# A fused attention and top-2 expert kernel: slots transposed three tiles ahead, packed expert numbers, longer memsets behind scatters

## The edit

Four things are changed.

1. **Transposes.** With AHEAD = 3 the loop's step j transposes slot j + 3 and VectorE takes its parts; in step 0 slots 2 and 3 are done together. The buffers of parts grow from three to four (NXS).
2. **Experts' numbers.** VectorE multiplies the numbers with powers of 16 and adds them in sixes (`weighted`, `words`) ahead of the copy to `erow`, which makes eight words of 47 numbers. TensorE, ScalarE and VectorE each load the eight words once (`words_on`) and take a tile's number out of its word by a division and a remainder (`expert_of`) on the engine's sequencer. TensorE's load and its waits for the second weights stand ahead of attend(14), its first addresses right behind it.
3. **Memset.** The one behind a scatter of results is 128x480; the one behind the last of them goes, as does one ahead of the scatters of rows.
4. **Around the loop's start.** The two idle matmuls go; the weight parts of experts 0 to 4 are dealt out differently over the last tiles of attention (HIGH, LOW), with the low part of expert 2 behind attended(14).

The diff, with most of its context cut:

```diff
@@ -31,7 +31,7 @@
     TOP = 8
-    assert D == P and HID == NCH * P and E <= P
+    assert D == P and HID == NCH * P and E <= 16
     ROW = D + 2
@@ -39,9 +39,15 @@
     NW = E // WG
-    NHB, NYB, NXS, NPB = 3, 6, 3, 4
+    NHB, NYB, NXS, NPB = 3, 6, 4, 4
+    AHEAD = 3
     XG = [0, 2, 4, 8, 12, 24, 36, TILES]
     IDS = 12
+    IN_WORD = 6
+    WORDS = TILE_COLS // IN_WORD
+    assert WORDS * IN_WORD == TILE_COLS
     NYL = 8
@@ -50,7 +56,6 @@
     FIRST = 4
-    KEEP_WARM = 2
     WARM_UP = 7
     ACT_TILES = [(0,), (0, 1), (0, 1), (0, 1)]
@@ -131,6 +136,9 @@
         sent_of = sb("sent_of", [P, 2, NYB], F32)
+        sixteens = sb("sixteens", [P, IN_WORD], F32)
+        weighted = sb("weighted", [P, WORDS, IN_WORD], F32)
+        words = sb("words", [P, WORDS], I32)
         second = sb("second", [P, TILE_COLS], I32)
...
         sumsq = sb("sumsq", [P, E], F32)
@@ -146,7 +154,7 @@
         rinv = sb("rinv", [P, NT], F32)
-        tick = sb("tick", [P, 2, 352], F32)
+        tick = sb("tick", [P, 2, 480], F32)
         loaded = sb("loaded", [P, 1], F32)
@@ -254,6 +262,7 @@
         erow_done = sem("erow_done")
+        words_done = sem("words_done")
         gap_done = sem("gap_done")
...
         gates_done = sem("gates_done")
@@ -300,6 +309,16 @@
+        def words_on(engine):
+            _, got = nc.values_load_multi_w_load_instructions(
+                words[0:1, :], engines=[engine], min_val=0, max_val=16 ** IN_WORD - 1,
+                skip_runtime_bounds_check_because="sums of numbers below 16")
+            return got
+        def expert_of(got, j):
+            return got[j // IN_WORD] // 16 ** (j % IN_WORD) % 16
         def groups_until(t):
@@ -309,8 +328,8 @@
         SQUARES = {0: (0,), 1: (1,), 2: (2,), 3: (3, 4), 4: (5, 6), 5: (7, 8), 6: (9, 10, 11), 7: (12, 13, 14, 15)}
-        HIGH = {12: (0,), 13: (1, 2), 14: (3, 4)}
-        LOW = {13: (0,), 14: (1, 2)}
+        HIGH = {12: (0, 1), 13: (2,), 14: (3, 4)}
+        LOW = {13: (0, 1)}
...
         LOW_LATE = {j: (j + 3,) for j in range(E - 3)}
@@ -434,7 +453,6 @@
             normalise(1)
-            step(pool.memset(tick[:, 0, :], 0.0))
...
             for g in range(NG):
@@ -456,7 +474,8 @@
                     pool.wait_ge(room_made, j - 1)
-                pool.memset(tick[:, j % 2, :], 0.0).then_inc(room_made, 1)
+                if j < TILES - 1:
+                    pool.memset(tick[:, j % 2, :], 0.0).then_inc(room_made, 1)
...
         def _(act):
@@ -567,17 +586,12 @@
-            act.wait_ge(erow_done, 1)
+            act.wait_ge(words_done, 1)
             act.wait_ge(tables_done, 1)
-            ids = {}
+            got = words_on(mybir.EngineType.Activation)
             for j in range(TILES):
-                if j % IDS == 0:
-                    z = min(j + IDS, TILES)
-                    _, got = nc.values_load_multi_w_load_instructions(
-                        erow[0:1, j:z], engines=[mybir.EngineType.Activation], min_val=0, max_val=E - 1,
-                        skip_runtime_bounds_check_because="the numbers of experts are clamped")
-                    ids.update(zip(range(j, z), got))
-                bias_of = [b1t[:, bass.ds(ids[j], 1), c:c + 1].rearrange("p a c -> p (a c)") for c in range(NCH)]
+                e = act.snap(expert_of(got, j), min_val=0, max_val=E - 1)
+                bias_of = [b1t[:, bass.ds(e, 1), c:c + 1].rearrange("p a c -> p (a c)") for c in range(NCH)]
                 for b in bias_of:
...
                 act.wait_ge(l1_done, j + 1)
@@ -678,6 +692,8 @@
+            for n in range(IN_WORD):
+                dve.memset(sixteens[:, n:n + 1], float(16 ** n))
             moments(0)
...
             normalise(0)
@@ -744,6 +760,10 @@
                 dve.wait_ge(erow_made, 1)
+                step(dve.tensor_tensor(weighted[:, :, :], pO[1][:, 0:TILE_COLS].rearrange("p (w n) -> p w n", n=IN_WORD),
+                                       sixteens[:, None, :].broadcast_to([P, WORDS, IN_WORD]), ALU.mult))
+                with nc.allow_low_precision(reason="whole numbers below 2 to the 24"):
+                    dve.tensor_reduce(words[:, :], weighted[:, :, :], AX.X, ALU.add).then_inc(words_done, 1)
                 dve.tensor_copy(erow[:, 0:2 * TILE_COLS], pO[1][:, 0:2 * TILE_COLS]).then_inc(erow_done, 1)
             def gaps():
@@ -845,6 +865,7 @@
             attended(NT - 2)
+            low(2)
...
                 here = slice(XG[n], XG[n + 1])
@@ -861,17 +882,10 @@
-            ids = {}
             def y_of(j):
-                if j % IDS == 0:
-                    z = min(j + IDS, TILES)
-                    _, got = nc.values_load_multi_w_load_instructions(
-                        erow[0:1, j:z], engines=[mybir.EngineType.DVE], min_val=0, max_val=E - 1,
-                        skip_runtime_bounds_check_because="the numbers of experts are clamped")
-                    ids.update(zip(range(j, z), got))
-                factor = unscale[:, bass.ds(ids[j], 1)]
-                bias = b2t[:, bass.ds(ids[j], 1), :].rearrange("p a d -> p (a d)")
+                e = dve.snap(expert_of(got, j), min_val=0, max_val=E - 1)
+                factor = unscale[:, bass.ds(e, 1)]
+                bias = b2t[:, bass.ds(e, 1), :].rearrange("p a d -> p (a d)")
                 dve.lower_ap(factor)
...
                 dve.wait_ge(l2_done, j + 1)
@@ -891,13 +905,15 @@
             dve.wait_ge(erow_done, 1)
+            dve.wait_ge(words_done, 1)
             dve.wait_ge(tables_done, 1)
+            got = words_on(mybir.EngineType.DVE)
             dve.wait_ge(b2_in, 16)
...
             for j in range(TILES):
-                if j + 2 < TILES:
-                    slot_parts(j + 2)
+                for i in range(j + AHEAD if j else 2, min(j + AHEAD + 1, TILES)):
+                    slot_parts(i)
                 if j >= 2:
...
                 if j + 1 in XG[1:-1]:
@@ -1115,14 +1131,6 @@
-            def load_ids(j):
-                if j % IDS == 0:
-                    z = min(j + IDS, TILES)
-                    _, got = nc.values_load_multi_w_load_instructions(
-                        erow[0:1, j:z], engines=[mybir.EngineType.PE], min_val=0, max_val=E - 1,
-                        skip_runtime_bounds_check_because="the numbers of experts are clamped")
-                    ids.update(zip(range(j, z), got))
             def slot_transpose(j):
...
                     n = XG.index(j)
@@ -1145,7 +1153,7 @@
                 if j < TILES:
-                    load_ids(j)
+                    ids[j] = pe.snap(expert_of(got, j), min_val=0, max_val=E - 1)
                     for c in range(NCH):
...
                             pe.lower_ap(w, for_matmul_weights=True)
@@ -1181,27 +1189,26 @@
+            for n in range(NW):
+                pe.wait_ge(w2_in[n], 16)
+            pe.wait_ge(words_done, 1)
+            got = words_on(mybir.EngineType.PE)
             attend(NT - 2)
+            addresses(0)
...
             weigh(NT - 1, 0, FIRST)
-            pe.wait_ge(exp_done, NT)
-            keep_busy(KEEP_WARM)
             slot_transpose(0)
...
             weigh(NT - 1, FIRST, TB).then_inc(o_done, 1)
-            for n in range(NW):
-                pe.wait_ge(w2_in[n], 16)
-            addresses(0)
             for j in range(TILES):
...
                     result(j - 2)
-                if j + 2 < TILES:
-                    slot_transpose(j + 2)
+                for i in range(j + AHEAD if j else 2, min(j + AHEAD + 1, TILES)):
+                    slot_transpose(i)
                 addresses(j + 1)
...
             addresses(TILES + 1)
```

## The program it belongs to

```python
def attn(xn):
    k = einsum('bsi,oi->bso', xn, Wk) + bk      # q and v alike
    scores = where(causal, einsum('bqd,bkd->bqk', q, k) * d ** (-0.5), -inf)
    return einsum('bqk,bkd->bqd', softmax(scores), v)

def ffn(xn):
    probs = softmax(einsum('bsd,de->bse', xn, Wr) + br)        # 16 experts
    topv, topi = top_k(probs, 2)
    gate = sum(one_hot(topi, 16) * topv[..., None], axis=-2)
    h = relu(einsum('bsd,edh->bseh', xn, W1) + b1)             # 128 to 512
    y = einsum('bseh,ehm->bsem', h, W2) + b2                   # 512 to 128
    return einsum('bse,bsem->bsm', gate, y)

out = x + attn(layernorm(x)) + ffn(layernorm(x))
```

## Where the time went without the edit

| | |
|---|---|
| median of 3 runs | 174.63 us (174.34 to 175.57) |
| the profiled execution | 173.69 us, of which span 171.9 us |
| TensorE busy | 149.3 us, 87% |
| GpSimd busy | 114.7 us, 67% |
| ScalarE busy | 112.8 us, 66% |
| VectorE busy | 109.5 us, 64% |
| granted TensorE clock | full in all 40 slices |
| chain that ended last | PE 70%, DVE 10%, issue 5%, DMA 4%, ACT 4%, POOL 3% |

### Its profile

How to read it: one execution, slowest core, us unless ns; L and a number is a source line. 1 busy time by engine, 2 the same in 40 slices (tenths; PEclk the granted TensorE clock), 3 DMA queues, 4 the chain that set the end, 5 groups by cost and what they waited for, 6 DMA issues and landing times.

```text
span 171.9 us, 4903 instructions
## 1 busy us (share of the span) xinstructions
PE 149.3 (87%) x1392; PEld 130.6 (76%) x1392; DVE 109.5 (64%) x437; ACT 112.8 (66%) x335; POOL 114.7 (67%) x196
## 2 busy tenths in 40 slices
PE   5788989997599997899797999799999999989561
PEld 5655645776477687799696899799998899979450
DVE  1799757966866686579669677666535344434573
ACT  3587979888565675299597675887687576457000
POOL 7425888888888881008595578598687866876930
PEclk9999999999999999999999999999999999999999
DMA  4659999954115722535555411001010001010894
GB/s 137 157 216 408 407 409 410 301 151 190 51 47 163 147 64 57 112 85 129 118 123 121 117 47 49 18 3 43 32 35 30 29 18 37 23 43 18 296 308 128
DMA packets 24649, 22.69 MB, mean 132 GB/s; under 512 B 5649, under 2 KB 18331, under 8 KB 24496
## 3 DMA queue, kind: packets, MB, share of 16 engines
q1 hardware_dynamic: 22096, 18.14, 35.1%
q0 software_dynamic: 2528, 4.24, 7.1%
HBM read 16.02 MB, written 7.32 MB: 136 GB/s over the span
## 4 chain that ended last, share of the span: by engine, by line
PE 70%; DVE 10%; issue 5%; DMA 4%; ACT 4%; POOL 3%; DVEq 1%; SPq 1%; POOLq 0%
PE pOO L1180 23%; PE pOO L1081 8%; PE pS L1048 8%; PE pS L1167 7%; PE pS L1169 5%; PE pS L1168 5%; PE pT L1135 4%; PE pT L1061 4%; DMA w<-pairs_dram 3%; PE pS L1000 2%; PE pOO L972 1%; DVE xT L860 1%; DVE xT L861 1%; DMA pairs_dram<-ybuf,pair 1%; ACT xT L479 1%
## 5 line engine op out<-in xcount | busy, mean ns | idle before, releaser
L588 ACT ACTIVATE xT<-pS,b1t 128x128 f32<-128x128 f32 x188 | 54.3, 385 | 27.8 <-PE pS L1169 27.7
L453 POOL DMA_INDIRECT pairs_dram<-ybuf,pair x47 | 47.2, 1005 | 33.7 <-DVE ybuf L880 28.2
L1180 PE MATMUL pOO<-w,xT 128*128 x376 | 51.8, 281 | 0.2 <-DVE ybuf L880 0.2
L1180 PEld LDWEIGHTS pOO<-w,xT 128*128 128x128 f32 x376 | 45.5, 192 | 0.3 <-issue 0.3
L445 POOL DMA_INDIRECT slots_dram<-rows,slotrow x32 | 31.3, 979 | 13.5 <-POOL tick L447 7.8
L1167 PE MATMUL pS<-xT,w1hi 128*128 128x128 f16 x188 | 34.1, 220 | 6.0 <-DVE xT L861 4.5
L1169 PE MATMUL pS<-xT,w 128*128 128x128 f16 x188 | 33.9, 219 | 0.0
L1168 PE MATMUL pS<-xT,w1hi 128*128 128x128 f16 x188 | 33.9, 219 | 0.0
L860 DVE CAST xT<-pT 128x128 f16<-128x128 f32 x47 | 13.5, 288 | 28.8 <-PE pT L1135 23.9
L1167 PEld LDWEIGHTS pS<-xT,w1hi 128*128 x188 | 21.3, 113 | 8.6 <-DVE xT L861 6.1
L1081 PEld LDWEIGHTS pOO<-v,probsT 128*128 128x128 f32 x144 | 17.9, 191 | 9.5 <-issue 7.2
(11 more groups left out here) (148 smaller groups left out, 219.1 us busy)
## 6 DMA issues: line engine op xcount, KB each, us to landing
w<-in_L_ffn_W SPq DMA_DIRECT2D x8, 1024.0 KB, 8.9
slots<-slots_dram SPq DMA_DIRECT2D x47, 65.0 KB, 2.0
w<-pairs_dram SPq DMA_DIRECT2D x8, 256.0 KB, 5.4
slots_dram<-slots SPq DMA_DIRECT2D x16, 65.0 KB
xin<-in_L_attn_x SPq DMA_DIRECT2D x4, 256.0 KB, 3.1
b2t<-in_L_ffn_b SPq DMA_DIRECT2D x1, 1024.0 KB
out<-xin SPq DMA_DIRECT2D x8, 128.0 KB, 2.2
pairs_dram<-ybuf,pair POOLq DMA_INDIRECT x47
```

The costliest lines, as they stand in the source:

```text
L453: pool.indirect_dma_start(pairs_dram, bass.IndirectOffsetOnAxis(ap=pair[:, j:j + 1], axis=0), ybuf[:, j % NYB, :], None, bounds_check=NT * ...
L588: ins = nc.scalar.activation(hid[:, j % NHB, here], pA(j)[:, here], ACT.Relu, bias=bias_of[c])
L1180: ins = pe.matmul(pO[r % 2][:, 0:D], hid[:, r % NHB, c * P:(c + 1) * P], second_weights(r, c), start=(c == 0), stop=(c == NCH - 1))
```

## Timing with the edit

Faster: a run takes 3.5% less time than it did.

The changed kernel takes 167.45 us (median of 4 runs, 166.86 to 168.28); the kernel before, beside it on the same chip, took 174.90 (174.34 to 175.57). The ratio is 0.965 with a 95% interval of 0.960 to 0.970. That is faster, inside the range on record (166.3 to 174.8), but 4 us under the time forecast (171.6), outside the forecast's own range (170.0 to 172.9) and next to the rival that was given 0.15, "the late signals go away" (166.3).

What follows compares the result with a forecast made beforehand. TensorE's chain up to the start of tile 41's scatter was taken as the bound. Terms -2.0, -2.1, +0.5, +0.65 and 0 made -3.0 from the median 174.63: 171.6 us, own range 170.0 to 172.9, overall range 166.3 to 174.8.

Steps and rivals of the forecast that it cites:

- the late signals go away: Rival: wider scatter spacing frees TensorE's signals; 4.3 of stalls and 2.0 before tile 41's y return: 166.3 us, chance 0.15.
- Loads, -2.0: Expert loop: eight words loaded once per engine replace loads of twelve numbers, removing four delays that sum to 2.0 us.
- "issue" of 0.3: Sign expected before hidden after the first tiles: no register load and no wait marked issue of 0.3 us or more.
- Unpacking, +0.5: A divide and remainder per tile on three sequencers: mostly hidden, five stalls at 0.1 us; ends 0 and 1.2.
- Three tiles ahead, -2.1: Expert loop: earlier transposes remove stalls before hidden, but result is late next; 2.1 of 4.3 us returns; ends 0 and 4.3.
- the five stalls of one trace: TensorE idling before hidden, released by VectorE's slot parts, five times between 84.75 and 130.23, costing 4.3 us in all.
- Memset, +0.65: GpSimd's longer memset costs 0.13 us more, delaying the signal at each of five stalls; ends 0 and 2.6.
- One of the prediction's own signs of being wrong: In the loop: casts no longer waiting over 1 us while scatters follow each other would show the prediction wrong.
- the pause behind a memset stays as it is: Argument against the freed-signals rival: on GpSimd the next scatter is usually waiting already, so spacing gives no longer pause.
- The rival that TensorE itself is late: Matmuls really end late, so three ahead returns nothing; loads and a little unpacking remain: 172.7 us, chance 0.15.
- Start, 0 (-0.3 to +0.4): Start of the loop: dropped idle matmuls, moved weight parts and added word arithmetic all end at unmoved DMAs, so 0 us.
- The sum: Loads -2.0, three ahead -2.1, unpacking +0.5, memset +0.65, start 0: -3.0 us, giving 171.6 from the median 174.63.

Runs made afterwards that it cites:

- the second execution of the changed kernel: The changed kernel, nothing altered, run again beside the kernel with VectorE's load moved: 168.77 us (167.59 to 169.99), ratio 0.955 to the kernel before.

## Afterwards

### Why the prediction was right in its range and wrong in its steps

**Loads, -2.0: right.** The loop of the words alone is 1.97 shorter (one execution each; the two profiles of the kernel before differ by 1.1 there), and no "issue" of 0.3 stands before hidden in after. The load of eight words took 0.78 to 0.85 (777 ns on TensorE, 854 on VectorE), inside the estimate of 0.57 to 0.92. The Trainium skill's "Runtime: NRT & Kernel Launch", Instruction fetch mechanics, would have made it an estimated 1.6, by a figure for loads that the page describes as coming from HBM; the trace, where the words lie in SBUF, shows about 0.1 a register.

**Unpacking, +0.5: too dear.** 39 tiles at 1.726 leave no room for it. The sequencers had it done under other work, which was the lower end of its range. Only at the start do the addresses of tile 2 lie on the path, and there one of the register operations takes 157 ns instead of 74.

**Three tiles ahead, -2.1: wrong, about 0.** The mechanism was as described: stalls leave hidden and come up before result. What failed is the sizing at the five stalls of one trace. Where signals stay late, TensorE being on time in one place only leads it into the next late one: alone, three ahead brought nothing (loop 74.71, lateness 36.5). Beside the new memset one pair of executions shows it worth 1.39 in the loop, two of three others at like lateness show nothing, and it costs 1.21 at the start.

**Memset, +0.65: wrong in sign, -4.8 to -5.3 in loop and lag.** The step that failed is "where a signal comes free at the end of a memset, it comes 0.13 later". The end of the memset was only a witness: a late signal arrives 1.32 to 1.60 or 0.61 to 0.68 after the start of a scatter, whatever the memset, and with 352 the first of these falls round the memset's end. One of the prediction's own signs of being wrong came, too: from tile 6 on nine casts had waited over 1 us before, and in after the longest waits 1.00. The rival had the effect and priced it at 166.3; what was held against it, that the pause behind a memset stays as it is, is true (0.16 and 0.17) and does not matter. What changed with it was the distance of the scatters, from 1.56 to 1.67 (1.69 was forecast). That the memset's length does not decide is shown by a shorter one at a longer distance, and that the distance does is what five settings fit, with the step from 1.56 to 1.67 clear of the spread; what in a scatter delays TensorE's signals is not shown. The rival that TensorE itself is late falls as far as it said that nothing would be returned: with the memset alone changed, the same matmuls took 3.4 less in the loop. Whether the matmul or its signal is held while scatters run can't be told from these rows.

**Start, 0 (-0.3 to +0.4): wrong, +1.45.** The prediction had VectorE's load "ahead of slot parts that wait for a transpose anyway", and didn't look whether that transpose would be done first; 0.45 of the start is that load. It named that slots 2 and 3 must be transposed ahead of hidden of tile 1, and not that slot 4 then waits ahead of hidden of tile 2, with the addresses behind it.

**The sum** was -3.0 against -6.8 in the traces: the late signals returned 4.8 to 5.3 in place of costing 0.65, and three ahead and the start gave 3.6 less than assumed. The parts don't add up exactly: the lag shrinks with the memset alone and with the words alone, and each part is taken from one execution. That the time fell inside the range is owed to the rival, not to the sum.

### What to carry to other kernels

Where several engines wait long for one that has finished, look at what a third does at that time, and try its spacing before the order of the work: one number in a memset was worth more than a deeper pipeline. A deeper pipeline only moves a stall to the next consumer as long as the cause stays, and its first steps must be followed through, queue by queue. Price an edit also by what it changes beside its own cost; here the longer memset was costed as 0.13 us of delay, and what it changed was the distance of what stands round it.

### What was not expected of the hardware

- TensorE's completions reached VectorE and ScalarE up to 3.07 us late while GpSimd sent indirect DMAs 1.55 us apart, and at most 0.66 late at 2.1 apart. Late ones arrived at two times after a scatter's start, 0.61 to 0.68 and 1.32 to 1.60, in all 14 profiles.
- An indirect DMA behind a wait for the engine's own memset started 0.77 us after that memset; without the wait 0.16. The scatters of rows, which wait in the same way, start 0.29 behind their memsets (7.8 us in 27 in the kernel before).
- The granted clock fell to 0.50, the lower of its two levels (1.2 GHz), for 3.4 us ahead of tile 41's scatter in three of the 14 profiles. In the second execution of the changed kernel it did so at the start of the loop, where TensorE had been busy for 0.60 of the 2.0 us from 73 to 75 (TensorE by windows: us, busy, granted clock, DMA share, GB/s):

```profile
73.00:73.50 0.50, 0.17 (x4) 1.00 0.47 112
73.50:74.00 0.50, 0.23 (x1) 1.00 0.63 139
74.00:74.50 0.50, 0.07 (x1) 1.00 0.52 115
74.50:75.00 0.50, 0.13 (x3) 1.00 0.24 63
75.00:75.50 0.50, 0.50 (x11) 0.85 0.03 6
75.50:76.00 0.50, 0.50 (x5) 0.50 0.59 125
...
78.50:79.00 0.50, 0.50 (x8) 0.74 0.11 17
```

Hidden of tile 4 came 1.63 later for it, which is all by which that loop (68.94) exceeds the first one's 67.31. The first execution had the same gap at the start and kept its clock, and so did four other kernels with that start (3.76 to 3.80), so the gap alone does not decide it.
